# Expert blocks ordered by batch, a block plan on partitions, and sums of six batches moved between the expert blocks

## What was changed

Four things change.

- The plan orders blocks by the batch in which a block's first row lies, and by expert within a batch. `hist` keeps the fill of every region after every batch. The tables are made with one (batch, expert) pair on each partition: PE transposes `hist` into a column, sums counts with a triangular matrix, and adds up the two table rows with two more products (`plan_pe`); DVE works on narrow tiles between them (`plan_dve`). `early_table`, `table` and their tensors go.
- The sums are made by DVE alone (`combine`, one quarter of a batch's sum at a time, four instructions). From block step 55 (`JOIN`) each block step has one quarter, which gives batches 0 to 5 in the 24 steps 55 to 78. Batches 6 and 7 follow after the last block. ACT and POOL have no part in it.
- SP fetches batches 0 and 1 behind the load of block 58, stores batch 0 and fetches batch 2 behind the load of block 67, then batch 1 and 3 behind block 71, batch 2 and 4 behind block 75, and the rest after its last load. Two batches are in flight. A fetch waits for as many blocks as `complete(n)` says: 48, 48, 48, 48, 55, 63, 71 and 79.
- The loops of DVE end at block 48 and those of SP at block 56; the blocks behind are written out. The 16 row scatters of batch 7 go two to a block from block 8 to 13 and one to a block from 14 to 17 (one to a block from 8 to 23 before), and SP's filling of region ends is behind block 19 (block 16 before).

```diff
+        def plan_of(part):
+            groups, blocks = (FULL, slice(0, EARLY)) if part == 0 else (NB, slice(EARLY, NTAB))
+            return groups, groups * NE, blocks, blocks.stop - blocks.start, 0 if part else 1
+        PLAN_DVE = {(LAST, 0): (1,), (LAST, 1): (3,)}
+        PLAN_DVE_LATE = {(LAST - 1, NPR - 2): ("caps",), (LAST - 1, NPR - 1): (0,), (LAST, 0): (2,), (LAST, 1): (4,), (LAST, 2): (5,)}
+        PLAN_PE = {(LAST - 1, NPR - 1): 0, (LAST, 0): 1, (LAST, 1): 2}
...
-        TAIL_POOL.update({8 + q: (q,) for q in range(SCATTERS)})
-        TAIL_TABLE = {11 + n: n for n in range(8)}
-        PADS = 17
+        TAIL_POOL.update({8 + q: (2 * q, 2 * q + 1) for q in range(6)})
+        TAIL_POOL.update({14 + q: (12 + q,) for q in range(4)})
+        TAIL_PLAN_PE = {11: 0, 14: 1, 17: 2}
+        TAIL_PLAN_DVE = {12: 0, 13: 1, 15: 2, 16: 3, 18: 4}
+        PADS = 20
+        def complete(n):
+            return min(NBLK, max(EARLY + NE, (S * TOP * (n + 1) + NE * (BLK - 1)) // BLK))
...
+        FETCH_FROM = JOIN + 3
+        FETCH = {FETCH_FROM: range(YB)}
+        STORE = {JOIN + (n + 1) * TOP + UN: n for n in range(NB) if JOIN + (n + 1) * TOP + UN < NBLK}
...
+            def combine(n, k):
+                dve.wait_ge(ld_y[n % YB][k], 16 * (n // YB + 1))
+                for c in range(TC):
+                    if k:
+                        dve.wait_ge(summed, n * SUMS + (k - 1) * TC + c + 1)
+                    here = x_all[:, n * TC + c, :]
+                    dve.scalar_tensor_tensor(here, yk[:, n % YB, k, c, :], wt[:, n * TC + c, k:k + 1], here,
+                                             ALU.mult, ALU.add).then_inc(summed, 1)
...
+                    if m >= JOIN:
+                        combine(*divmod(m - JOIN, TOP))
                 if starts(m, LAG):
                     finish(m - LAG, j - LAG)
             def blocks_end():
                 finish(NBLK - 2, END - 2)
                 finish(NBLK - 1, END - 1)
+                for n in range(NB - 2, NB):
+                    for k in range(TOP):
+                        combine(n, k)
...
+            def fetch(n):
+                if n >= YB:
+                    sp.wait_ge(summed, (n - YB + 1) * SUMS)
+                for j in range(UN):
+                    sp.wait_ge(y_sent[j], BC * 16 * -(-(complete(n) - j) // UN))
+                for k in range(TOP):
+                    sp.dma_start(yk[:, n % YB, k], y_rows[n, :, k]).then_inc(ld_y[n % YB][k], 16)
```

More of the change, by code:

```diff
@@ L492, in layer_kernel @@
-        EARLY_TABLE = {0: (0, 1), 1: (2, 3), 2: (4, 5)}
+                dve.wait_ge(plan_mm[part], 3)
+                dve.tensor_copy(par_at[:, blocks], bank[0:1, 64:64 + nb]).then_inc(at_rdy, 1)
+                dve.tensor_scalar(row_at[:, blocks], bank[0:1, 128:128 + nb], float(BLK), float(NE * REGION), ALU.mult, ALU.add)\
+                    .then_inc(at_rdy, 1)
+            else:
+                dve.wait_ge(no_done, 1)
+                dve.tensor_scalar(done[0:q, 1:2], ends[0:q, :], float(EARLY), None, ALU.min).then_inc(now, 1)
+                dve.wait_ge(now, 13)
+                dve.scalar_tensor_tensor(done[0:q, 0:1], first[0:q, :], float(EARLY), done[0:q, 1:2], ALU.min, ALU.subtract)\
+                    .then_inc(now, 1)
@@ L519, in load_at, with run_blocks @@
                 eng.load(regs[LAG + q:LAG + q + 4], table[0:1, bass.ds(it * UN + q, 4)])
[L521 removed]
+        def run_blocks(eng, step, drain, made, regs=None, table=None, rest=None, looped=REST):
             def keep():
@@ L538, in run_blocks @@
                     step(it * UN + j, j)
-            for first, end in ((PEEL // UN, EARLY // UN), (EARLY // UN, REST)):
+            for first, end in ((PEEL // UN, EARLY // UN), (EARLY // UN, looped)):
                 if first == EARLY // UN and rest:
@@ L546, in run_blocks @@
                         step(it * UN + j, j)
+            for it in range(looped, REST):
+                keep()
+                load(it)
+                for j in range(UN):
+                    step(it * UN + j, j)
             keep()
@@ L687, in _ @@
             assert loaded[0] == NE
[L688 to L703 removed]
+            run_blocks(sp, block_rows, lambda: None, LEAD - 1, rows, row_at, rest, looped=FETCH_FROM // UN)
+            for n in range(LATE_STORES, NB):
+                store(n)
                 if n + YB < NB:
@@ L764, in _ @@
             run_blocks(pool, block_out, lambda: None, 0)
-            for n in range(NB):
-                here = x_all[:, n * TC + CH_D:(n + 1) * TC, :]
-                for k in range(TOP):
-                    pool.wait_ge(weighed, (n * TOP + k + 1) * (TC - CH_D))
-                    if k:
-                        pool.wait_ge(sum_p, n * SUM_P + k)
-                    pool.tensor_tensor(here, here, yk[:, n % YB, k, CH_D:TC, :], ALU.add).then_inc(sum_p, 1)
         @block.scalar
@@ L924, in _ @@
             run_blocks(act, block_act, blocks_end, LEAD, at, par_at, lambda: act.wait_ge(at_rdy, 4))
-            for n in range(NB):
-                for k in range(TOP):
-                    act.wait_ge(ld_y[n % YB][k], 16 * (n // YB + 1))
-                    for c in range(CH_D, TC):
-                        rows = yk[:, n % YB, k, c, :]
-                        act.activation(rows, rows, ACT.Copy, scale=wt[:, n * TC + c, k:k + 1]).then_inc(weighed, 1)
         @block.vector
```

285 lines of the change are left out of this document (133 added, 152 removed).

## The program it belongs to

```python
x = x + _L0_attn_ref(_layernorm(x, axis=-1), Wq, Wk, Wv, Wo, rel_bias)
h = _layernorm(x, axis=-1)
logits = -jnp.sum((h[:, :, None, :] - keys) ** 2, axis=-1) + jnp.einsum('bld,ed->ble', h, rw) + rb
topv, topi = jax.lax.top_k(logits, 4)
w = jax.nn.softmax(topv, axis=-1)
hidden = jax.nn.gelu(jnp.einsum('bld,efd->blef', h, w1) + b1, approximate=False)
exp_out = jnp.einsum('blef,edf->bled', hidden, w2) + b2
x = x + jnp.sum(w[..., None] * jnp.take_along_axis(exp_out, topi[..., None], axis=2), axis=2)
```

## Where the time went without the edit

| | us |
|---|---|
| median of 3 runs (lowest, highest) | 1183.62 (1182.61, 1184.65) |
| the profiled execution | 1181.06 |
| its span, first to last instruction | 1179.2 |
| PE busy in the span | 1078.7 |
| DVE busy | 865.9 |
| ACT busy | 885.4 |
| POOL busy | 719.7 |

### Profiler output for the unedited kernel

How to read it: one execution, slowest core, us unless ns; L and a number is a source line. 1 busy time by engine, 2 the same in 40 slices (tenths; PEclk the granted TensorE clock), 3 DMA queues, 4 the chain that set the end, 5 groups by cost and what they waited for, 6 DMA issues and landing times. The chain is left out here.

```text
span 1179.2 us, 27274 instructions
## 1 busy us (share of the span) xinstructions
PE 1078.7 (91%) x8436; PEld 854.5 (72%) x8437; DVE 865.9 (73%) x2510; ACT 885.4 (75%) x2114; POOL 719.7 (61%) x901
## 2 busy tenths in 40 slices
PE   6899999999999999999999998998987899999920
PEld 3667776777777777777777776776987899999920
DVE  6778888799889889989988988984664344444447
ACT  5778887888888888888888887886745566666644
POOL 1554545765675675676567466566566666666656
PEclk9999999999999999999999999999999999999975
DMA  7666676766766676676666667787242222222145
GB/s 216 181 189 199 203 234 179 199 183 169 198 184 183 177 190 189 174 194 177 182 193 192 175 175 214 241 253 225 77 141 66 73 75 72 64 60 66 35 151 206
DMA packets 138116, 193.22 MB, mean 164 GB/s; under 512 B 19215, under 2 KB 110871, under 8 KB 137992
## 3 DMA queue, kind: packets, MB, share of 16 engines
q1 hardware_dynamic: 128840, 174.83, 52.3%
q0 software_dynamic: 9152, 16.88, 4.3%
HBM read 103.26 MB, written 90.33 MB: 164 GB/s over the span
## 5 line engine op out<-in xcount | busy, mean ns | idle before, releaser
L726 POOL TENSOR_SCALAR shared<-shared,rinv 128x512 f32<-128x512 f32 x512 | 350.3, 695 | 288.9 <-DVE rinv L967 286.8
L799 ACT ACTIVATE shared<-shared,nmax 128x512 f32<-128x512 f32 x512 | 365.9, 716 | 114.9 <-DVE nmax L961 105.5
L961 DVE CUSTOM_DVE_ANT_0 shared<-bank,shared 128x512 f32<-128x512 f32 x512 | 334.1, 680 | 13.7 <-PE bank L1250 8.6
L758 POOL DMA_INDIRECT y_dram<-yb,home x158 | 177.3, 1122 | 107.3 <-issue 90.8
L1369 PE MATMUL bank<-shared,act_h 128*128 x1264 | 161.7, 282 | 18.9 <-DVE yb L1118 15.5
L977 DVE STREAM_TRANSPOSE turned<-shared 128x512 f32<-128x512 f32 x256 | 166.8, 689 | 12.7 <-issue 12.0
L1369 PEld LDWEIGHTS bank<-shared,act_h 128*128 128x128 f32 x1264 | 151.6, 196 | 27.6 <-issue 27.2
L1266 PE MATMUL bank<-idn,shared 128*128 128x128 f32 x1024 | 149.6, 277 | 10.9 <-ACT pt_e L805 9.4
L367 POOL DMA_INDIRECT xs_dram<-copies,slot x128 | 134.9, 1054 | 38.2 <-issue 21.1
L1266 PEld LDWEIGHTS bank<-idn,shared 128*128 128x128 f32 x1024 | 116.2, 141 | 47.0 <-issue 20.7
L805 ACT ACTIVATE pt_e<-bank 128x512 f32<-128x512 f32 x256 | 144.0, 592 | 1.2 <-PE bank L1266 1.2
(11 more groups left out here) (153 smaller groups left out, 1998.6 us busy)
## 6 DMA issues: line engine op xcount, KB each, us to landing
pt_dram<-turned SPq DMA_DIRECT2D x512, 128.0 KB
pt_d<-pt_dram SPq DMA_DIRECT2D x128, 512.0 KB
xb<-xs_dram SPq DMA_DIRECT2D x79, 129.0 KB
shared<-in_experts SPq DMA_DIRECT2D x16, 514.0 KB
shared<-y_dram SPq DMA_DIRECT2D x32, 256.0 KB, 6.9
shared<-roll_dram SPq DMA_DIRECT2D x4, 768.0 KB, 7.3
y_dram<-yb,home POOLq DMA_INDIRECT x158
xs_dram<-pad_sb SPq DMA_DIRECT2D x17, 129.0 KB, 2.3
```

The lines of the kernel that those rows point to most:

```text
L726: pool.tensor_scalar(tile, tile, rinv[:, 2 * v + hh:2 * v + hh + 1], 1.0, ALU.mult, ALU.mult)\
L758: pool.indirect_dma_start(y_dram, bass.IndirectOffsetOnAxis(ap=home[:, j, c:c + 1], axis=0), yb[:, j, c, :], None, bounds_check=last_row, ...
L799: act.activation(prob[:, v, hh, :], prob[:, v, hh, :], ACT.Exp, bias=nmax[:, n:n + 1], scale=-1.0, accum_out=rsum[:, n:n + 1]).then_inc(ex ...
L961: dve.tensor_tensor_reduce(prob[:, v, hh, :], score_bank(v, hh)[:], strips[:, 2 * i + hh, v * P:v * P + S], -1.0, BIG, ALU.add, ALU.min, n ...
```

## Measured

The kernel now needs 2.7% less time.

The change takes 1150.05 us in the median (1147.02 to 1155.39, 9 runs) against 1182.42 us of the kernel before on the same chip; the ratio is 0.973, with a 95% interval of 0.9708 to 0.9753. The profiled execution took 1148.61 us, its span 1146.7 us. Predicted were 1147.0 us, from 1137 to 1157.

A forecast was written before the change was run, and what follows sets the result against it. PE was taken to bound the blocks from 24 on, with 48.5 us following the last block. Savings of 33.4 + 2.3 + 1 = 36.7 from 1181.06 give 1144.4; plus 2.6 for the runs' median, 1147.0 us, 80% range 1137 to 1157.

The forecast's parts named there:

- The end stage: After the last block: batches 0 to 5 leave it, so 48.5 us becomes 15.1, 33.4 us less.
- Closing drain: At the end: POOL's drain, 9.1 us after its last instruction, is over at 12.1 us, before the end at 15.1.
- Early plan: Between reciprocals in steps (7,0) to (7,2): 6.65 us becomes 4.3, 2.3 us less (3.2 less to 2.3 more).
- Late plan: Steps 11 to 18: long DVE instructions go, short ones and PE products come, 1 us less (0 to 8).
- Sums between blocks: Ahead of `finish` in 24 late steps: four sums, 1.1 us, fit DVE's wait for PE; 0 us, 4 if overrun.
- Rival 1: Late blocks: fetches miss by 2 us three times, short waits overrun by 0.3 us twelve times; 1157 us, chance 0.11.
- Rival 3: Blocks 8 to 24: unknown stalls go with long plan instructions or row scatters; 1136 us, or 1125 if all; chance 0.09.
- Rival 4: Last 24 blocks: DVE passes from covered to bound, not faster, 1184 us and more; chance 0.04 together with rival 5.

## Review

### Why the prediction was right, and where it missed

- **The end stage** was the whole of the gain, as said: 48.53 became 15.26 us (14.2 to 16.1 in other traces with the same end) against 15.1 predicted. Step by step: first fetch 4.3 after the last result, as predicted; first quarter 2.7 after that, not 3.4; last quarter done at 12.5, not 12.6; store 2.3.
- **Closing drain.** That it would not end last was right, but the cause was wrong: it starts when POOL is done, and takes 4.13 to 11.08 us with no add ahead of it. At 11.08 it is over 12.1 us after the last result, still under 14.2, so nothing hung on it; a shorter end would meet it.
- **Early plan: the step that failed.** I put it at 2.3 us less, with 3.2 as the bound "0 for the waits". DVE's steps gave 3.3, but the sum ended at step (7,2). Behind it POOL waits for a landing that the faster steps now reach early, and step (7,3) takes 1.1 to 2.8 us back. I had not asked what is late next when a step becomes faster.
- **Late plan: failed too.** Its 1 us (0 to 8) can't be seen: blocks 0 to 24 took 112.3 and 108.7 us in two traces with the old plan, and 110.0 to 113.5 in those of the new one with the scatters as in the change. Plan and order together were to bring 3.3 us; the two kernels that differ by them show 0.4.
- **Sums between blocks** at 0 was right, within the spread: blocks 52 to 78 take 94.6 us in the mean of ten traces with sums there (92.2 to 96.3) and 93.5 in three without (92.3 to 94.7), 1.1 us apart, with spreads that overlap. DVE's wait for PE fell to 1.0 us a block, not to the 0.6 that I gave, and the blocks stayed at PE's pace. The 4.6 us that the profile shows for the last 54 blocks is spread, as the second trace of the change has 190.7.
- **Rival 1** (fetches late) fell: the sums waited twice, both in the end. **Rival 3** was half right: the stalls belong to the row scatters. It expected that the change would lessen them, but there are 16 scatters before and after, and 79.9 us became 78.7.
- **Rival 4** priced a sum beside POOL's adds at 0.57 us, which is its time from start to end, against 0.28 us from one sum to the next; from one to the next it is 0.495. No forecast term hung on it: the sums between the blocks were 0.26 to 0.27 us apart.
- Sum: 33.3 by the end stage less about 1 for the sums and with nothing from the plan is 32 to 33, and the medians differ by 32.4; predicted were 36.7. The shortfall of 4 is the plan's 3.3 and what the sums may cost. That 1150.05 lies only 3 above the forecast is in part luck: the kernel before took 1182.42 here, and the forecast set out from 1183.62, which is 1.2 us.

### What to carry to other kernels

Work that only follows a kernel's last block and needs no complete data can go into the slack of an engine that the blocks wait for anyway; price it from that engine's wait per block, and check that its inputs arrive, here by the one row that lists what the sums waited for. When a step on the chain becomes faster, look for the next in-order queue with a wait for a landing: a saving of 3.3 us at step (7,2) was mostly a new wait at (7,3). Count POOL's indirect transfers per block as a cost of the whole chain, too, and settle a stall whose cause the profile does not name by doubling the suspect in a place that has none of the others.

### What was not expected of the hardware

- A transfer that POOL issues from a list of indices, beyond two a block, cost the blocks 1.4 to 1.5 us, with 512 to 1024 bytes a row alike; the same copies issued by ACT as plain transfers cost nothing beyond the spread. By 112.6 against 94.7 us PE's work is not independent of POOL's queue. The Trainium skill, "SBUF — State Buffer", section "Who interferes with whom", says "PE and ACT never wait on anyone." That is said of SBUF's ports, and no row here shows PE waiting at one: in the late blocks it waits for DVE, which started 1.9 to 3.6 us after PE's product, and for the gaps inside a group the profile names no cause.
- POOL's closing drain took from 4.13 to 11.08 us behind the same last scatter, and the length goes with the kernel: 4.13 and 4.14 in two executions of the change, 10.59 in both kernels with spaced scatters, 11.08 with one scatter per block, all with the same end.
- One kernel's 54 steady blocks took 190.7 us in one execution and 199.0 in another; a difference of 4 us between two single profiles is no finding.
